# Row maxima's second part on VectorE, and their transposes moved to the start of a quad

**Trace summary.** The page is one execution under the profiler, slowest core; times in us unless marked ns, Lnnn a source line. Parts: engine busy times, 40 slices in busy tenths (PEclk is TensorE's granted clock), DMA queues, the critical chain, the costliest instruction groups (busy, mean ns, idle before and its releaser), DMA issues.

```text
span 768.9 us, 13307 instructions
## 1 busy us (share of the span) xinstructions
PE 639.2 (83%) x3953; PEld 287.4 (37%) x3957; DVE 496.5 (65%) x976; ACT 378.7 (49%) x708; POOL 479.8 (62%) x425
## 2 busy tenths in 40 slices
PE   4239788889788995999799979997899879888997
PEld 2127332333233432343234323432343334332466
DVE  5417699778989889675567656666666657741111
ACT  3124255555544653465455555565456545547521
POOL 3326073985597465965598459955994599357800
PEclk9655599999978997899899998999899989979999
DMA  5392134016600463017500660066006600501011
GB/s 165 112 295 98 59 85 156 30 44 187 198 28 32 106 212 106 3 37 221 175 20 33 197 198 26 32 195 196 31 32 188 185 37 32 159 25 56 29 55 55
DMA packets 39758, 79.34 MB, mean 103 GB/s; under 512 B 3467, under 2 KB 22827, under 8 KB 39726
## 3 DMA queue, kind: packets, MB, share of 16 engines
q1 hardware_dynamic: 25550, 54.64, 22.5%
q10 hardware_dynamic: 14176, 24.30, 10.3%
HBM read 63.62 MB, written 14.75 MB: 102 GB/s over the span
## 4 chain that ended last, share of the span: by engine, by line
PE 43%; DMA 6%; DVE 4%; issue 4%; ACT 2%; ACTq 1%; DVEq 0%
PE pv_bank L459 11%; PE st_bank L445 8%; PE s_bank L432 8%; DMA Q<-cT 6%; PE st_bank L447 2%; PE s_bank L434 2%; DVE neg_limits L1074 2%; ACT PT L740 2%; PE m L404 2%; PE m L467 1%; PE m L410 1%; PE pv_bank L655 1%; PE m L655 1%; PE st_bank L640 1%; PE s_bank L640 1%
## 5 line engine op out<-in xcount | busy, mean ns | idle before, releaser
L1074 DVE TENSOR_REDUCE neg_limits<-s_bank 128x1 f32<-128x512 f32 x512 | 339.2, 683 | 173.9 <-PE s_bank L434 172.1
L740 ACT ACTIVATE PT<-st_bank 128x512 f32<-128x512 f32 x512 | 292.1, 598 | 229.5 <-PE st_bank L447 224.6
L445 PE MATMUL st_bank<-Q,K 74*128 74x512 bf16 x512 | 203.8, 400 | 46.2 <-DMA Q<-cT 31.9
L432 PE MATMUL s_bank<-K,Q 74*128 74x512 bf16 x512 | 209.6, 412 | 36.9 <-DVE neg_limits L1074 22.9
L459 PE MATMUL pv_bank<-PT,vaug 128*9 128x512 f32 x1024 | 143.4, 634 | 3.5 <-ACT PT L740 0.9
L869 POOL TENSOR_TENSOR qk_prod<-k_near,nat 128x1152 f32<-128x1152 f32 x32 | 84.7, 2648 | 79.8 <-DMA k_near<-k_rows 79.8
L432 PEld LDWEIGHTS s_bank<-K,Q 74*128 74x128 bf16 x512 | 53.7, 105 | 204.1 <-DVE neg_limits L1074 94.1
L434 PE MATMUL s_bank<-band_b,ident_b 128*128 128x132 bf16 (+1 forms) x512 | 119.9, 234 | 0.0
L447 PE MATMUL st_bank<-band_b,ident_b 128*128 128x136 bf16 (+1 forms) x512 | 117.2, 229 | 0.0
L445 PEld LDWEIGHTS st_bank<-Q,K 74*128 74x128 bf16 x512 | 51.6, 101 | 128.9 <-ACT PT L740 46.2
L925 POOL TENSOR_TENSOR v_near<-v_near,rest_data 128x1152 f32<-128x1152 f32 x32 | 77.6, 2455 | 10.4 <-DMA v_near<-v_rows 10.4
(11 more groups left out here) (184 smaller groups left out, 671.8 us busy)
## 6 DMA issues: line engine op xcount, KB each, us to landing
v_near<-v_rows SPq DMA_DIRECT2D x8, 2304.0 KB, 15.1
k_near<-k_rows ACTq DMA_DIRECT2D x16, 1152.0 KB, 12.4
Q<-q_parts_dram SPq DMA_DIRECT2D x32, 288.0 KB
K<-k_parts_dram SPq DMA_DIRECT2D x96, 96.0 KB
q_parts_dram<-q_parts SPq DMA_DIRECT2D x24, 128.0 KB, 7.9
k_parts_dram<-k_parts SPq DMA_DIRECT2D x24, 128.0 KB, 7.0
k_rows<-nat ACTq DMA_DIRECT2D x8, 256.0 KB, 3.7
v_rows<-nat ACTq DMA_DIRECT2D x8, 256.0 KB, 3.9
```

The costliest lines, as they stand in the source:

```text
L432: pe.matmul(bank, Q[0:ROWS, q, g, n * P:(n + 1) * P], K[0:ROWS, q, g, :], start=True, stop=True)
L445: pe.matmul(bank[:, :], K[0:ROWS, q, g, n * P:(n + 1) * P], Q[0:ROWS, q, g, :], start=True, stop=True)
L740: act.activation(PT[:, n, g, :], st_bank[u % 2][:, :], ACT.Exp).then_inc(S["exp_ready"], 1)
L1074: dve.tensor_reduce(neg_limits[:, q, u // TB, u % TB:u % TB + 1, 0], s_bank[u % 4][:, :], AX.X, ALU.max, negate=True).then_inc(S["max_read ...
```

**Starting point.**

| | before |
|---|---|
| time, median of 3 runs (lowest to highest) | 775.27 us (767.81 to 776.72) |
| the profiled execution: time / span in the profile | 770.7 us / 768.9 us |
| TensorE matmul busy | 639.2 us (83%) |
| VectorE busy | 496.5 us (65%) |
| GpSimd busy | 479.8 us (62%) |
| ScalarE busy | 378.7 us (49%) |
| mean granted TensorE clock | 0.909 of full speed |
| one batch, from the first `near` sum of one (316.11 us) to that of the next (394.94 us) | 78.8 us |

**Task.**

```python
xn = _layernorm(x, axis=-1)
# attention, per batch and head
attn_weights = jnp.einsum('btd,bsd->bts', q, k)
rel_logits = jnp.einsum('btd,md->btm', q, rel_k[0])
attn_weights = attn_weights + _rel_to_abs(rel_logits)
attn_probs = jax.nn.softmax(attn_weights, axis=-1)
attn_output = jnp.einsum('bts,bsd->btd', attn_probs, v)
attn_output = attn_output + jnp.einsum('btm,md->btd', _abs_to_rel(attn_probs), rel_v[0])
...
x = x + attention(xn) + experts(xn)
```

**Change tried.** The subtraction that makes the second bf16 part, and the sum of both parts (`c_used`), go from GpSimd (`second_part`) to VectorE: the subtraction follows the row maxima at once, the sum comes a step later (`used_maximum`). The transpose of the maxima goes from steps 10, 9, 8, 9 of the four quads to steps 3, 2, 2, 7, with ScalarE's copy and DMA; in quad 1 it thereby stands ahead of `load_k_near`, which goes from (1, 5) to (1, 6), and behind `save_kv`, which goes from (0, 14) to (1, 1). The other jobs of bank `m` are shifted around it: the key projection from (0, 3) to (0, 8), the four natural projections to (0, 10) to (1, 0), the transposes of the quad's output by at most one step, the relative logits' first half from (2, 6) to (2, 8). GpSimd does all four `near_products` after `near_minus_max` (two of them stood before it), and VectorE sums them at (2, 3), (2, 6), (2, 9), (2, 12).

```diff
 # TensorE, between(b, q, u, last)
-                    if (q, u) == (0, 3):
-                        pe.wait_ge(S["qT_ready"], b + 2)
-                        pe.wait_ge(S["rest_ready"], 2 * (b + 1) + 1)
+                    if (q, u) == (0, 8):
+                        pe.wait_ge(S["cT_ready"], c_count + 1)
+                        wait(pe, S["o_raw_ready"], QUADS * b)
                         project_T(m, 1)
...
-                    if (q, u) == (2, 6):
+                    if (q, u) == (2, 8):
                         pe.wait_ge(S["o_raw_ready"], o_count)
                         relative(m, 0)
                     if (q, u) == (2, 14):
-                        pe.wait_ge(S["cT_ready"], c_count + 1)
+                        pe.wait_ge(S["near_ready"], 2 * (b + 1) + 1)
                         relative(m, 1)
...
+                if u == (3, 2, 2, 7)[q]:
...
+                        transpose_c(b, q + 1)
...
+                if u == (6, 5, 5, 5)[q]:
...
                         transpose_o(b, q - 1)
-                if u == (10, 9, 8, 9)[q]:
...
-                        transpose_c(b, q + 1)
...
 # ScalarE, body
+                        if u == (3, 2, 2, 7)[q]:
+                            if q < QUADS - 1:
+                                copy_c(b, q + 1)
+                            elif not last:
+                                copy_c(b + 1, 0)
...
-                            if (q, u) == (0, 14):
+                            if (q, u) == (1, 1):
                                 save_kv(b + 1)
-                            if (q, u) == (1, 5):
+                            if (q, u) == (1, 6):
                                 load_k_near(b + 1)
...
 # GpSimd: second_part is gone
-                second_part(b, 2)
-                if not last:
-                    for n in range(2):
-                        near_products(b + 1, n)
-                second_part(b, 3)
                 near_minus_max(b)
                 if not last:
-                    for n in range(2, TB):
+                    for n in range(TB):
                         near_products(b + 1, n)
...
 # VectorE, row_maximum
+                dve.wait_ge(S["row_max_ready"], 2 * (QUADS * b + q + 1))
+                dve.tensor_tensor(c_parts[:, 1, :, :], neg_c[:, :, :], c_parts[:, 0, :, :], ALU.subtract)\
+                    .then_inc(S["c_ready"], 1)
+
+            def used_maximum(b, q):
+
+                dve.wait_ge(S["c_ready"], QUADS * b + q + 1)
+                wait(dve, S["near_c_ready"], b)
+                dve.tensor_tensor(c_used[:, :, q * G:(q + 1) * G], c_parts[:, 0, :, :].rearrange("p g n -> p n g"),
+                                  c_parts[:, 1, :, :].rearrange("p g n -> p n g"), ALU.add).then_inc(S["c_used_ready"], 1)
...
-            NEAR_QK_AT = ((2, 0), (2, 3), (2, 8), (2, 11))
+            NEAR_QK_AT = ((2, 3), (2, 6), (2, 9), (2, 12))
...
+                        if q < QUADS - 1 and u == 1:
+                            used_maximum(b, q + 1)
...
-                            if (q, u) in ((2, 7), (2, 15)):
-                                near_logits(b + 1, (u - 7) // 8, m)
+                            if (q, u) in ((2, 9), (2, 15)):
+                                near_logits(b + 1, (u - 9) // 6, m)
...
+                            if (q, u) == (3, 9):
+                                used_maximum(b + 1, 0)
```

More of the change, by code:

```diff
@@ L534, in between @@
                         project_T(m, 0)
-                    if (q, u) == (0, 3):
-                        pe.wait_ge(S["qT_ready"], b + 2)
-                        pe.wait_ge(S["rest_ready"], 2 * (b + 1) + 1)
+                    if (q, u) == (0, 8):
+                        pe.wait_ge(S["cT_ready"], c_count + 1)
+                        wait(pe, S["o_raw_ready"], QUADS * b)
                         project_T(m, 1)
-                    if (q, u) == (0, 7):
+                    if (q, u) == (0, 10):
                         pe.wait_ge(S["rest_ready"], 2 * (b + 1) + 2)
-                        wait(pe, S["o_raw_ready"], QUADS * b)
                         project(m, 0)
-                    if (q, u) == (0, 11):
-                        pe.wait_ge(S["cT_ready"], c_count + 1)
-                        project(m, 2)
-                    if (q, u) in ((0, 9), (0, 13)):
-                        n = (u - 7) // 2
+                    if (q, u) in ((0, 12), (0, 14), (1, 0)):
+                        n = (UNITS * q + u - 10) // 2
                         pe.wait_ge(S["nat_ready"], TB * (b + 1) + n)
                         project(m, n)
-                    if (q, u) == (2, 6):
+                    if (q, u) == (2, 8):
                         pe.wait_ge(S["o_raw_ready"], o_count)
@@ L553, in between @@
                     if (q, u) == (2, 14):
-                        pe.wait_ge(S["cT_ready"], c_count + 1)
+                        pe.wait_ge(S["near_ready"], 2 * (b + 1) + 1)
                         relative(m, 1)
-                if u == 5:
-                    if q == 0 and not first:
+                if u == (3, 2, 2, 7)[q]:
+                    if q == 0:
                         if last:
-                            pe.wait_ge(S["cT_ready"], c_count)
                             pe.wait_ge(S["x_res_ready"], b - 1)
@@ L561, in between @@
                         else:
-                            pe.wait_ge(S["rest_ready"], 2 * (b + 1) + 2)
+                            pe.wait_ge(S["qT_ready"], b + 2)
+                            pe.wait_ge(S["rest_ready"], 2 * (b + 1) + 1)
+                        transpose_c(b, 1)
+                    elif q < QUADS - 1:
+                        if q == 1 and not last:
+                            pe.wait_ge(S["nat_ready"], TB * (b + 2))
+                        else:
+                            pe.wait_ge(S["o_raw_ready"], o_count - 1)
+                        transpose_c(b, q + 1)
+                    elif not last:
+                        pe.wait_ge(S["o_raw_ready"], o_count)
+                        transpose_c(b + 1, 0)
@@ L563, in between @@
+                if u == (6, 5, 5, 5)[q]:
+                    if q == 0 and not first:
+                        pe.wait_ge(S["cT_ready"], c_count + 1)
                         transpose_o(b - 1, QUADS - 1)
                     if q > 0:
-                        if q == 1 and not last:
-                            pe.wait_ge(S["nat_ready"], TB * (b + 2))
-                        elif q == 3 and not last:
+                        if q == 3 and not last:
                             pe.wait_ge(S["near_ready"], 2 * (b + 2))
+                        elif q == 3:
+                            pe.wait_ge(S["o_raw_ready"], o_count - 1)
@@ L591, in between @@
-                if (q, u) == (3, 7) and not first:
-                    pe.wait_ge(S["o_raw_ready"], o_count)
+                if (q, u) == (3, 9) and not first:
+                    if last:
+                        pe.wait_ge(S["o_raw_ready"], o_count)
+                    else:
+                        pe.wait_ge(S["cT_ready"], c_count + 1)
                     transpose_attn(b - 1, m)
-                if (q, u) == (3, 12) and not first:
-                    if not last:
-                        pe.wait_ge(S["cT_ready"], c_count + 1)
+                if (q, u) == (3, 13) and not first:
@@ L801, in body @@
                         exp_unit(b, q, u)
-                        if u == 3:
+                        if u == (3, 2, 2, 7)[q]:
+                            if q < QUADS - 1:
+                                copy_c(b, q + 1)
+                            elif not last:
+                                copy_c(b + 1, 0)
+                        if u == (4, 3, 3, 3)[q]:
                             if q > 0:
@@ L806, in body @@
                                 copy_pv(b - 1, QUADS - 1)
[L807 to L811, removed]
-                        if not last:
[L813 to L816, removed]
-                            if (q, u) == (0, 14):
+                        if not last:
+                            if (q, u) in ((0, 0), (0, 8)):
+                                copy_qkT(b + 1, u // 8, m)
+                            if (q, u) in ((0, 10), (0, 12), (0, 14), (1, 0)):
+                                copy_nat(b + 1, (UNITS * q + u - 10) // 2, m)
+                            if (q, u) == (1, 1):
                                 save_kv(b + 1)
-                            if (q, u) == (1, 5):
+                            if (q, u) == (1, 6):
                                 load_k_near(b + 1)
@@ L882, in fill_vaug @@
                     .then_inc(S["vaug_ready"], 1)
[L884 to L892, removed]
             def near_minus_max(b):
@@ L963, in _ @@
                 fill_vaug(0, q)
-            second_part(0, 0)
             def body(b, last):
                 first = isinstance(b, int) and b == 0
-                second_part(b, 1)
                 if not first:
@@ L1247, in _ @@
                 max_unit(0, 1, u)
+            used_maximum(0, 0)
```

(16 more changed lines are left out.)

**Outcome.** Slower: a run takes 3.1% more time than it did.

The changed kernel takes 796.37 us (median of four runs, 793.62 to 797.86) against 772.59 us for the kernel before, measured beside it: the ratio is 1.0306, with a 95% interval of 1.023 to 1.0381. It is 3% slower. The profiled execution took 797.09 us, and its span is 795.3 us.

A forecast was written before the change was run, and what follows sets the result against it. The prediction took TensorE's order of steps as the bound, held by a small DMA of the row maxima. It summed 775 - 28 - 17 + 11 = 741 us, with 722 to 765 as the range.

The forecast's parts named there:

- 28 us of waits: Before the first logits of a quad: about 28 of TensorE's 31.9 us of waits for the row maxima come off.
- 17 us of slow clock: Behind the wait for the row maxima, TensorE's half clock costs about 2.5 us more; 7 x 2.5 = 17 us saved.
- 11 us added for late sums: Quad 2: near products behind the near maxima make VectorE's sums late; 1.5 us a batch allowed, 11 us in all.
- the two tiny operations: Two small operations added per quad on VectorE, called tiny and given no term in the sum.
- the small transfer: DMA of the row maxima's two rows, 9.09 us behind the key window's loads; to be issued some 14 steps ahead.
- the one wait: TensorE's wait for the small transfer before quad 2; some 5 us run at half clock behind it.
- The strongest way to the other side: Late sums make VectorE lag, delaying relative logits and next maxima; TensorE loses 8 us in seven batches, half clock after: 786 us.

**Why the prediction was wrong.**

The kernel was forecast at 741 us, faster; it took 796.4 us, 3% slower than the 772.6 us measured beside it.

**The main cause of the loss is what the sum left out: the jobs of the shared PSUM bank that were moved in quad 0.** With quad 0's order alone put back, all else as changed, the kernel took 764.8 us, 31.6 us less. The prediction's sum had three terms (28 us of waits and 17 us of slow clock taken off, 11 us added for late sums), the two tiny operations at nothing, and no term for the moved projections, transposes and the save, though they stood in the diff. This is the step that failed first. Two parts of it were measured apart. Exchanging the key projection and the transpose of the maxima back in quad 0 took the time to 777.5 us: with the transpose first, the query projection, VectorE's subtraction behind it (`rest`), the transpose, ScalarE's copy and its DMA issue follow one another, and `pv` at step 5 waits for a copy behind them on ScalarE (10.6 us in seven waits, 1.5 us each). The waits in quad 0 themselves fell only from 2.9 to 1.5 us a batch; the larger part is clock, as TensorE was busy at half clock for 144.7 us in the changed kernel's trace and for 100.5 us in this one's. Moving the natural projections and the save ahead of quad 1 removed the waits for the next batch's key rows (21.9 us in five before the edit, one of 9.7 us, at the program's start, after it), and quads 1 and 2 took 19.9 us less; but quad 0, with four projections in four steps, took 11.0 us more, so the time was 789.7 us. The two parts make 25.6 of the 31.6 us; the rest was not measured apart.

**That the small transfer could be taken off TensorE: right as a wait.** Its wait fell from 31.9 us in nine waits to 6.5 us in one, which stands in the program's first quad, and quad 1 of batch 5 went from 19.59 to 16.57 us. That first wait was 5.6 us in the kernel before, so no more than 26 of the 31.9 us were within the change's reach, where the sum took 28.

**That those 28 us would come off the time: wrong in this kernel.** This is the step that failed in the gain. The transfer stood in the chain of waits, but two others landed at nearly the same moment. In batch 3 of the kernel before, the trace has the small transfer landing at 382.19 us, the key window's second half at 381.85 us, and the next batch's first key rows at 379.14 us; without the wait of 4.29 us quad 2 would have begun at 378.0 us. So each of the others could become the next wait, and whether it did hung on what else was moved. In the changed kernel the next wait is the key rows: their loads stand on SyncE's queue behind one that waits for the last natural projection, were issued 4.6 to 6.3 us into quad 1 (2.2 to 3.9 us before), took 12.67 us to land in the batch shown, and are wanted 3 us sooner; quads 1 and 2 together won 2.2 us. With the transpose of quad 1 alone moved early and the sums of the near products left in their old steps, the kernel took 780.8 us, 1.3% slower than the one before: quad 1 won 16.6 us, and quad 2 lost 21.9 us behind products that start only when the key window lands. With quad 0's order put back and the rest as changed, the key rows held TensorE only at the program's start, no wait in quad 2 of batches 3 to 6 was over 1.0 us, and quads 1 and 2 won 25.7 us; but quad 0 took 7.2 us, quad 3 11.3 us and the last batch 2.4 us more than in the kernel before, so that 764.8 us, 1% faster, is all that the gain came to.

**That 17 us of slow clock would go with the wait: wrong in sign.** The matmuls took 21.6 us more for the same work, at a mean granted clock of 0.886 for 0.909; TensorE was busy at half clock for 144.7 us and not for 98.0. The prediction tied half clock to the one wait. The trace has it behind new waits as well, though not behind every one. With quad 0's order put back it was still 96.2 us, the least of all runs, so this term came in none. Quad 2 of batch 5, in the changed kernel and then with quad 0's order put back (start and end, length, busy time and count of each engine, granted clock, DMA share and rate):

```profile
556.94:582.98 26.04, 20.86 (x116) 8.29 (x114) 13.81 (x27) 10.44 (x20) 18.50 (x12) 0.74 0.16 53
```

```profile
533.39:552.72 19.33, 16.88 (x116) 7.38 (x115) 12.34 (x24) 10.12 (x20) 16.73 (x9) 1.00 0.11 41
```

The same 116 matmuls are busy for 20.86 us at a clock of 0.74 and for 16.88 us at full clock; the first of the two begins with a wait of 5.2 us for the key rows, and its 0.74 is the mean of a stretch at 1.2 GHz, within and behind the wait, and of 2.4 GHz later.

**That late products would cost 11 us: near in size, the way was not shown.** With two products ahead again the kernel took 781.6 us, about 15 us less by the medians (its executions range from 776.2 to 792.8 us). VectorE's wait for them fell from 49.5 to 20.3 us, but the transposes in quad 3 waited 12.3 us as against 12.6. How the 15 us came back is open, and lateness alone does not set a price: with quad 0's order put back VectorE waited 60.8 us for the products, longer than in the changed kernel, and the time was 764.8 us. Nor is quad 3's loss of 13 us over the kernel before settled: it was 11 to 18 us in every run that kept quad 3's new order, and in each of them the transposes of the maxima at step 7 of quad 3 waited 12 to 15 us for VectorE; it was 5 and 8 us in the two runs with the old order of quads 2 and 3. No run put that transpose back alone. The strongest way to the other side named in the prediction, late sums jamming VectorE and the bank, was forecast at 786 us, near the time that came, but its route was not the main one.

**That two operations on VectorE are tiny: wrong as rows, small in the time.** They took 35.9 us in all, where 64 of the shortest would take 10.5, because they stood behind GpSimd's running operations; with both made as reductions of one operand, which do not, the changed kernel took 790.0 us, about 6 us less by the medians, with ranges that overlap.

**What to carry to other kernels.**

Before a wait is counted as a gain, list what else lands within its length and at which step each is used: the transfers that were hidden behind the wait keep their own chain (here projections, save, window load, products, sums), and the next of them can become the wait. When jobs are moved to make room, price them too, above all jobs that share one buffer and cross several engines, and loads that stand in an in-order queue behind a wait for one of them. Here the early transfer lost time by itself, and won 25.7 us in its two quads where the sums and logits behind it were moved too and quad 0's order was kept.

**What the runs showed of the hardware.**

**A VectorE operation with two SBUF operands stands until GpSimd's running one has ended.** In the changed kernel (timeline: start, duration):

```profile
430.24 2.37 POOL L892 TENSOR_TENSOR pv_prod<-v_near,near_p 128x1152 f32<-128x1152 f32 x1
...
430.69 1.96 DVE L1066 TENSOR_TENSOR c_used<-c_parts 128x16 f32<-128x16 bf16 x1
```

GpSimd's product ends at 432.61 us, VectorE's sum of 16 numbers a partition at 432.65 us. The changed kernel has 64 of these small operations, 39 of them start while a GpSimd operation runs, and each of these ends 0.03 to 0.1 us behind it. The same sum as a reduction of one operand never stands (minimum, median and maximum of 32, in ns; first the changed kernel, then with reductions):

```profile
L1066 DVE TENSOR_TENSOR c_used<-c_parts x32: 153/214/1959, 83.5 to 719.9; 128x16 f32<-128x16 bf16 x32
```

```profile
L1072 DVE TENSOR_REDUCE c_used<-c_parts x32: 177/183/194, 82.8 to 714.7; 128x16 f32<-128x32 bf16 x32
```

The Trainium skill says so on its page "SBUF — State Buffer", section "Who interferes with whom": a VectorE instruction with two SBUF inputs contends with a GpSimd instruction that reads SBUF, and issue order decides which of two blocks the other, while `tensor_reduce` on trn2 never contends. The trace agrees, with 1.96 us against at most 0.194 us.

**A small save can lose its place to loads on another queue.** The value rows' save of 256 KB took 3.9 us to land where it was issued ahead of the key rows' loads, and 10.9 us (medians) where two of those three loads had been issued on SyncE's queue just before it.

**Little more idle time can cost TensorE much more clock.** The changed kernel idles only 4.8 us longer than the kernel before in 795.3 us, but its idle time falls in more places (36 waits of over 0.7 us from the first quad on, 23 in the kernel before): TensorE is busy at half clock for 144.7 us and not for 98.0, and its matmuls take 21.6 us longer.
